# Two halves of an attention tile back to back, late probabilities behind q and k, and q and k scaled on ScalarE

### What is the reference?

```python
xn = _layernorm(x, axis=-1)
s = _L0_attn_ref(xn, Wq, Wk, Wv, Wo, q_norm_w, k_norm_w)   # below
g = _silu(_L0_ffn_ref(xn, w_gate, w_up, w_down))           # silu(gate) * up, then down
x = x + s * g
...
q, k = _rmsnorm(q, q_norm_w), _rmsnorm(k, k_norm_w)
scores = jnp.einsum('bkgqd,bksd->bkgqs', qg, k) / math.sqrt(HD)
bias = jnp.where(rel > 0, NEG_INF, slopes[:, :, None, None] * rel)
attn = jax.nn.softmax(scores + bias[None], axis=-1)
out = jnp.einsum('bkgqs,bksd->bkgqd', attn, v)
return out.reshape(b, s, H * HD) @ Wo.T
```

### What was edited?

VectorE's `low_att` follows `scale_att` directly, without the scaling of q and k and the first low half of probabilities between them. `scale_qk` moves to ScalarE, where it stands behind `high_att` and consists of five copies with a scale, one for each head, in place of one VectorE operation. In steps 2, 3 and 4 the high halves of the probabilities come on ScalarE behind q and k, the squares and v, and on VectorE their low halves come one by one behind the second and later bias operations.

```diff
--- before.py
+++ after.py
@@ -53,6 +53,7 @@
 BLOCKS, SQUARE = 4, 32
 LAG = 2
 HIGH_SLOTS = 4
+LANDS_LATE = range(LAG, LAG + 3)
 HOMES = 2 * TILES - 1
 HOME_AT = [HOMES - 1 - i if i % 2 else 0 for i in range(TILES)]
 PER_TURN = BLOCKS * BLOCKS * 16
@@ -544,6 +545,15 @@
                     act.wait_ge(v_split, tile(U, i) - VBUFS)
                 act.activation(v_nat[:, i % VBUFS, :], acc_of(i, first)[:, BANK + P:BANK + KV], ACT.Copy).then_inc(v_staged, 1)
 
+            def scale_qk(U, i, first):
+                t, acc = tile(U, i), acc_of(i, first)
+                act.wait_ge(rq_done, t)
+                act.wait_ge(summed, t)
+                for h in range(G + 1):
+                    ins = act.activation(qk[i % 2][:, h * P:(h + 1) * P], acc[:, h * P:(h + 1) * P], ACT.Copy,
+                                         scale=rq[:, i % 2, h:h + 1])
+                ins.then_inc(qk_done, 1)
+
             def high_q(U, i, first):
                 act.wait_ge(qk_full, 2 * tile(U, i) - 1)
                 act.activation(qT_hi[:, i % 2, :], acc_of(i, first)[:, 0:G * P], ACT.Copy).then_inc(qk_high, 1)
@@ -615,12 +625,15 @@
                 def step(U, i, first, last):
                     if not (first and i <= LAG):
                         high_att(U, i)
+                    N, n = U + (i + 1) // TILES, (i + 1) % TILES
+                    if not (last and i >= TILES - 1) and not (first and i == 0):
+                        scale_qk(N, n, first and n)
                     V, p = U - (i < LAG), (i - LAG) % TILES
                     highs = [] if i >= TILES + LAG or first and i < LAG else list(range(p + 1))
-                    for j in highs[:HIGH_SLOTS]:
-                        high_probs(V, p, j)
-                    highs = highs[HIGH_SLOTS:]
-                    N, n = U + (i + 1) // TILES, (i + 1) % TILES
+                    if i not in LANDS_LATE:
+                        for j in highs[:HIGH_SLOTS]:
+                            high_probs(V, p, j)
+                        highs = highs[HIGH_SLOTS:]
                     if not (last and i >= TILES - 1):
                         high_q(N, n, first and n)
                         if n:
@@ -638,6 +651,10 @@
                     if i == LAG:
                         high_o(U, 0, not first)
                         high_o(U, 1, not first)
+                    if i in LANDS_LATE:
+                        for j in highs:
+                            high_probs(V, p, j)
+                        highs = []
                     if i < TILES:
                         for h in range(G - 1):
                             exp(U, i, h)
@@ -671,6 +688,8 @@
                         if b == 0:
                             for t in range(FIRST_X[1], HT):
                                 high_x(b, t)
+                        scale_qk(U, 0, True)
+                        scale_qk(U, 1, True)
                         if b == 0:
                             act.wait_ge(wcol_done, 1)
                         high_q(U, 0, True)
@@ -738,14 +757,6 @@
                 chained(dve.scalar_tensor_tensor(out=aa, in0=aa, scalar=-1.25 / 0.375, in1=aa, op0=ALU.add, op1=ALU.mult), 8)
                 chained(dve.scalar_tensor_tensor(out=yy, in0=aa, scalar=1.875 / 0.375, in1=yy, op0=ALU.add, op1=ALU.mult), 9)
 
-            def scale_qk(U, i, first):
-                t, acc = tile(U, i), acc_of(i, first)
-                dve.wait_ge(rq_done, t)
-                dve.wait_ge(v_staged, t)
-                dve.tensor_tensor(out=qk[i % 2].rearrange("p (g n) -> p g n", g=G + 1),
-                                  in0=acc[:, 0:(G + 1) * P].rearrange("p (g n) -> p g n", g=G + 1),
-                                  in1=rq[:, i % 2, :].unsqueeze(2).to_broadcast([P, G + 1, P]), op=ALU.mult).then_inc(qk_done, 1)
-
             def low_q(U, i, first):
                 dve.wait_ge(qk_high, 2 * tile(U, i) - 1)
                 dve.tensor_tensor(out=qT_lo[:, i % 2, :], in0=acc_of(i, first)[:, 0:G * P], in1=qT_hi[:, i % 2, :].bitcast(F32),
@@ -876,17 +887,14 @@
                     if not (first and i <= LAG):
                         scale_att(U, i)
                     N, n = U + (i + 1) // TILES, (i + 1) % TILES
-                    if not (last and i >= TILES - 1) and not (first and i == 0):
-                        scale_qk(N, n, first and n)
+                    if not (first and i <= LAG):
+                        low_att(U, i)
                     V, p = U - (i < LAG), (i - LAG) % TILES
                     lows = [] if i >= TILES + LAG or first and i < LAG else list(range(p + 1))
-                    for j in lows[:1]:
-                        low_probs(V, p, j)
-                    if not (first and i <= LAG):
-                        low_att(U, i)
-                    for j in lows[1:HIGH_SLOTS]:
-                        low_probs(V, p, j)
-                    lows = lows[HIGH_SLOTS:]
+                    if i not in LANDS_LATE:
+                        for j in lows[:HIGH_SLOTS]:
+                            low_probs(V, p, j)
+                        lows = lows[HIGH_SLOTS:]
                     if first and i == 0:
                         early_norms(tile(U, 2))
                     if first and i == 1 and U == 0:
@@ -908,6 +916,10 @@
                         add_y(U, i, first)
                     for k in range(sooner, chunks):
                         bias(U, i, k)
+                        if i in LANDS_LATE and k:
+                            for j in lows[:1]:
+                                low_probs(V, p, j)
+                            lows = lows[1:]
                         h, part = divmod(k, HEAD_CHUNKS[i])
                         if part == HEAD_CHUNKS[i] - 1 and h >= 2:
                             turn_blocks(U, i, h - 2)
@@ -933,9 +945,7 @@
                         if b:
                             for t in range(HT, TILES):
                                 low_x(b, t)
-                        scale_qk(U, 0, True)
                         early_norms(tile(U, 1))
-                        scale_qk(U, 1, True)
                         if b == 0:
                             for t in range(FIRST_X[1], HT):
                                 low_x(b, t)
```

### What does the profiler show before the change?

The page is one execution under the profiler, slowest core; times in us unless marked ns, Lnnn a source line. Parts: engine busy times, 40 slices in busy tenths (PEclk is TensorE's granted clock), DMA queues, the critical chain, the costliest instruction groups (busy, mean ns, idle before and its releaser), DMA issues.

```text
span 2488.7 us, 36949 instructions
## 1 busy us (share of the span) xinstructions
PE 2278.0 (92%) x10928; PEld 1866.5 (75%) x10928; DVE 1780.1 (72%) x3788; ACT 1327.0 (53%) x3700; POOL 777.2 (31%) x2053
## 2 busy tenths in 40 slices
PE   6899899999999999799988999999999999997998
PEld 5777777777777877578877777777777778775887
DVE  5787878787879787832457878888888888886232
ACT  3555555565556565533345565656565656554333
POOL 1323223232332323234514242424242424230443
PEclk8999999999999999999999999999999999999999
DMA  2776957585758585843318667576668777658223
GB/s 90 123 105 92 137 91 133 93 124 103 120 102 122 108 119 105 137 109 127 132 49 124 116 112 111 110 112 122 104 127 102 128 103 131 99 95 143 90 95 108
DMA packets 432681, 277.08 MB, mean 111 GB/s; under 512 B 104672, under 2 KB 399712, under 8 KB 428512
## 3 DMA queue, kind: packets, MB, share of 16 engines
q1 hardware_dynamic: 432480, 274.72, 62.6%
HBM read 119.12 MB, written 4.46 MB: 50 GB/s over the span
## 4 chain that ended last, share of the span: by engine, by line
PE 40%; DVE 21%; SPq 16%; issue 8%; POOL 5%; DMA 5%; ACT 5%; ACTq 0%; DVEq 0%; POOLq 0%
SPq L272 15%; PE out_ps L413 11%; DVE probs L774 9%; PE out_ps L401 6%; PE score_ps L474 5%; DMA pT_lo<-probs 5%; PE qkv_ps L474 4%; DVE probs L785 4%; POOL qkv_lo L1023 4%; PE qkv_ps L364 2%; PE even_ps L490 2%; PE even_ps L364 2%; DVE pT_lo L797 2%; ACT pT_hi L570 2%; DVE y L821 1%
## 5 line engine op out<-in xcount | busy, mean ns | idle before, releaser
L562 ACT ACTIVATE probs<-probs,low_min 128x896 f32<-128x896 f32 (+7 forms) x512 | 396.2, 775 | 378.5 <-DVE low_min L774 374.3
L797 DVE TENSOR_TENSOR pT_lo<-pT_lo,pT_hi 128x512 fp32r<-128x512 f32 x576 | 383.8, 693 | 152.0 <-ACT pT_hi L570 152.0
L785 DVE STREAM_TRANSPOSE probs<-probs 128x896 f32<-128x896 f32 (+7 forms) x512 | 382.8, 761 | 8.9 <-ACT probs L562 7.1
L570 ACT ACTIVATE pT_hi<-pT_lo 128x512 fp32r<-128x512 f32 x576 | 324.3, 617 | 87.2 <-DMA pT_lo<-probs 62.7
L993 POOL TENSOR_SCALAR rs_x<-sq_sum 128x5 f32<-128x5 f32 x122 | 24.8, 203 | 1078.6 <-ACT natural L538 1066.2
L401 PE MATMUL out_ps<-pT_hi,kv_hi 128*128 128x512 f32 x576 | 241.0, 418 | 65.7 <-DVE pT_lo L797 61.8
L413 PE MATMUL out_ps<-o_hi,attT_hi 128*128 128x512 f32 x512 | 222.1, 434 | 84.4 <-DVE attT_lo L812 84.3
L575 ACT ACTIVATE attT_hi<-att 128x512 fp32r<-128x512 f32 x128 | 80.9, 632 | 327.1 <-DVE att L805 325.8
L401 PE MATMUL out_ps<-pT_hi,kv_lo 128*128 128x512 f32 x576 | 230.3, 400 | 0.0
L401 PE MATMUL out_ps<-pT_lo,kv_hi 128*128 128x512 f32 x576 | 230.0, 399 | 0.0
L413 PE MATMUL out_ps<-o_lo,attT_hi 128*128 128x512 f32 x512 | 207.8, 406 | 0.0
(11 more groups left out here) (201 smaller groups left out, 6108.8 us busy)
## 6 DMA issues: line engine op xcount, KB each, us to landing
qkv_raw<-w_ffn_dram SPq DMA_DIRECT2D x44, 768.0 KB, 4.4
att<-rec_out_at SPq DMA_DIRECT2D x128, 256.0 KB, 4.9
pT_lo<-probs SPq DMA_DIRECT2D x256, 128.0 KB
pT_lo<-probs SPq DMA_DIRECT2D x256, 112.0 KB
pT_lo<-probs SPq DMA_DIRECT2D x256, 96.0 KB
qkv_raw<-w_qkv_dram SPq DMA_DIRECT2D x15, 1536.0 KB
pT_lo<-probs SPq DMA_DIRECT2D x256, 80.0 KB
o_raw<-w_o_dram SPq DMA_DIRECT2D x16, 1024.0 KB, 7.2
```

Source lines behind the costliest of these rows:

```text
L562: act.activation(row, row, ACT.Exp, scale=-1.0, bias=low_min[:, i % 2, h, HEAD_CHUNKS[i] - 1:HEAD_CHUNKS[i]], accum_out=row_sum[:, i % 2, ...
L570: act.activation(pT_hi[:, n % HIGH_SLOTS, :], home(i, j).bitcast(F32), ACT.Copy).then_inc(probs_high, 1)
L785: dve.transpose(row, row).then_inc(probs_turned, 1)
L797: dve.tensor_tensor(out=home(i, j), in0=home(i, j).bitcast(F32), in1=pT_hi[:, n % HIGH_SLOTS, :].bitcast(F32), op=ALU.subtract).then_inc(p ...
```

### How long did it take before?

| what | value |
|---|---|
| time, median of 2 runs | 2504.85 us (2496.67 to 2513.03) |
| time of the profiled execution | 2490.62 us |
| span of the profiled execution | 2488.7 us |
| TensorE matmuls busy | 2278.0 us, 92% of the span |
| VectorE busy | 1780.1 us, 72% |
| ScalarE busy | 1327.0 us, 53% |
| GpSimd busy | 777.2 us, 31% |
| share of TensorE in the chain that ended last | 40% |
| share of VectorE in that chain | 21% |
| share of the transfers' issue on SyncE in that chain | 16% |

### What happened to the run time?

New time over old: 1.0075, so slower.

The changed kernel takes 2520.86 us (median of 43 runs, 2510.41 to 2534.34), the kernel before in the same rounds 2501.8 us (42 runs). The ratio is 1.0075, 95% interval 1.0062 to 1.0089: a small loss, and well outside the range that was forecast. The profiled execution after spans 2517.6 us, before 2488.7 us, so the two traces differ by 28.9 us. The granted clock of TensorE is 0.976 of full speed after and 0.969 before, and explains no loss.

The account below looks back on a forecast made before the run. The prediction took TensorE to bound the attention steps, with small gaps whose largest class was the projection's wait for the attention's low half. Sum: 2505 - 63 + 10 = 2452 us, range 2422 to 2490.

Parts of the forecast that it names:

- 63 us: TensorE's waits for the attention's low half: three quarters of 84.3 us in 61 waits taken away by the new order.
- in steps 2 to 4 late probabilities come behind q and k, where scores still cover them: ScalarE and VectorE, steps 2 to 4: late probabilities hidden under scores; part of the 63 us gain, no cost of its own.
- The 61.8 us I leave as they are: TensorE's waits for low halves of probabilities in the weighing: unchanged, at ends of long steps behind exponentials that aren't moved.
- 10 us: Charge for scaling on ScalarE: estimated 1 us behind `high_att`, mostly hidden; q and k turning slips, long steps' high halves later.
- The turning of q and k slips about as forecast: TensorE's turning, where VectorE comes late: a slip of some 0.4 us, within the 10 us charge.
- The way to the other side: ScalarE's added 1 us precedes q, k, scores in all 128 steps, transfers' wait only moves: about 2530 us; slower, chance 0.04.

### Why was the prediction wrong?

The forecast was 2452 us, 2% faster, with a range of 2422 to 2490; the kernel takes 2520.86 us, 0.75% slower (ratio 1.0075, interval 1.0062 to 1.0089).

**The gain was there, of about the size forecast, and for a simpler reason.** The prediction saw that TensorE waits for the attention's low half only because VectorE does a low half of probabilities first, and counted 63 us for taking that away with the late order's help. In the step that it read the low half of probabilities ends at 722.94 us, the attention's begins at 722.95 (start us, us, what; the transfer landed at 721.57 us, 721.59 is the start of ScalarE's copy):

```profile
722.25 0.69 DVE pT_lo L797
```

Moving that one operation ahead, with nothing else changed, gave 2458.41 us, a ratio of 0.9806, 49 us of 2502 (44 us by the medians). The late order added nothing to it: at the better of the two places that were tried, directly behind q and k, the changed kernel took 0.9932 of the kernel before, and 0.9892 with no late order at all.

**The step that failed: "in steps 2 to 4 late probabilities come behind q and k, where scores still cover them."** The scores cover the transfer, but not VectorE's work, and the sum has no term for that. Without the late order 13 of 16 steps 3 take 12.2 us and three take 13.1 to 18.1; with it 15 take 13.4 or 13.5 and one 16.2: the rare long wait is gone, and the usual step is 1.2 us longer. What covers work on VectorE is TensorE's projection and turning, during which VectorE stood idle for 0.70, 1.94 and 1.29 us in one step 4 of the changed kernel. The scores and biases are the opposite: TensorE's next score waits for a bias operation of VectorE to free one of three banks, so low halves of 0.69 us among the biases delay scores, weighing and the next step. In step 4 TensorE's waits for biases went from nothing to 16.5 us over all units, and the step from 14.59 to 16.03 us on average. In step 2 VectorE even waits 0.82 us for a high half, while a bias whose scores are ready stands behind it. By the Trainium skill (PSUM — Partial Sum Buffer, Engine vs sequencer instructions) the queues of ScalarE, VectorE and GpSimd are strictly first in, first out; this trace agrees, with those 0.82 us.

VectorE's timeline of that step 2 in the changed kernel (start us, us, line, operation, idle before it):

```profile
713.27 0.69 DVE L808 TENSOR_TENSOR pT_lo<-pT_lo,pT_hi 128x512 fp32r<-128x512 f32 x1 [0.82 <-ACT pT_hi L580]
713.88 0.61 DVE L785 CUSTOM_DVE_ANT_0 probs<-score_ps,rel_sb,slope 128x384 f32<-128x384 f32 x1
```

and TensorE, which has its last score done and waits 1.35 us to weigh:

```profile
712.42 0.33 PE L388 MATMUL third_ps<-kv_hi,qT_lo 128*128 128x384 f32 x1
714.11 0.47 PE L402 MATMUL out_ps<-pT_hi,kv_hi 128*128 128x512 f32 x1 [1.35 <-DVE pT_lo L808]
```

**This is the main cause of the loss.** With the late order taken out and all else left, the changed kernel went from 2520.86 to 2474.6 us, from 1.0075 to 0.9892 of the kernel before, 46 us. With the late halves left behind q and k but moved directly there, out of the biases and ahead of squares and output weights, it went to 0.9932. The late halves cost more than the other part that loses, the scaling on ScalarE, from either side (46 us against 34 taken out of the changed kernel, 33 against 22 added to the low half alone), but the 12 us between them are near the noise: the intervals without the one and without the other, 0.985 to 0.9934 and 0.9914 to 0.9964, overlap. No run separates VectorE's place from ScalarE's. In the trace a low half among the biases waits for its high half in step 2 only (13 times, 10.7 us), so that in steps 3 and 4 it is VectorE's place that costs; in step 2, which is 1.06 us longer than before, it can be both.

**"The 61.8 us I leave as they are"**, said of TensorE's waits for low halves of probabilities, was the same error seen from TensorE: they rose to 93.8 us, and fell to 63.9 us when the late order was taken out. The waits of the long steps were nearly untouched, as forecast (61.8 us in steps 6 and 7 before, 64.0 after); the new ones are mainly in steps 2 and 3.

**The scaling on ScalarE was charged too little: 10 us, measured 34.** With the scaling put back on VectorE the changed kernel went to 2489.2 us, 0.9939 (1.36% of 2502 us is 34 us). Without late halves the difference is smaller, 22 us (0.9892 with the scaling on ScalarE and 0.9806 without it, intervals that touch). The term was an estimated 1 us behind the attention's high half; the five pieces take 1.38 us: a copy with a scale for each partition takes 367 ns, where the squares, from which the estimate came, take 290 to 310, and one starts some 253 ns behind the other. ScalarE's row of one step 3 in the changed kernel:

```profile
718.12 1.38 ACT L553 ACTIVATE natural<-even_ps,rq 128x128 f32<-128x128 f32 x5
```

The Trainium skill (ScalarE: Activation LUTs, What ACT_TABLE_LOAD costs) has 186 ns plus 0.833 ns per element for such an instruction with a constant scale and bias and about 93 ns more for each operand that differs by partition: an estimated 293 and 386 ns for 128 elements, which the trace roughly bears out with 290 to 310 ns and 367 ns. With the 93 ns by which it has neighbours overlap, five would take an estimated 386 + 4 x 293 = 1558 ns by that page; the measured 1.38 us decides.

The turning of q and k slips about as forecast where VectorE comes late (by 0.28 and 0.54 us in a step 3 and a step 4 of one unit), but TensorE's waits for scaled q and k sum to 30.3 us, 22 more than the 8.2 of before. In step 6 the next unit's weights come later too; they stay later in part with the scaling back on VectorE (12.1 us of waits, 18.5 in the changed kernel, 6.1 before), so that wait is only partly ScalarE's. With the attention's low half moved ahead and nothing else changed it is 13.5 us already. The low half itself is dearer at its new place: in step 6 it takes 1.97 us on average in the changed kernel and 0.92 before, and all 33 of its 128 operations that take over 0.8 us run at the same time as an operation of GpSimd, the other 95 beside none. How much of that reaches the whole time was not measured.

**The way to the other side was named, but not for the right reason.** The prediction feared ScalarE's added work in front of q, k and scores, at 2530 us, and gave slower by over 2% a chance of 0.04; the time came out within 2%, for which it had 0.46. That 2530 us lies near the measured 2520.86 is luck, since 33 to 46 of the 67 us that were lost come from the late halves, which that fear does not price. With the old order of VectorE that fear is borne out and more: the scaling moved alone takes 2570.73 us, ratio 1.0284, since the attention's low half then waits for ScalarE's scaling through the probabilities (112.8 us of TensorE's waits for it, 84.3 before). In the changed kernel the attention's low half comes first, which cuts that path; the late halves cost more than the scaling there (46 us against 34).

**The sum by runs.** Attention's low half first: 0.9806 of the kernel before. With the scaling on ScalarE as well: 0.9892. With late halves on top, the change as a whole: 1.0075. By the other way, low half first and late halves without the scaling: 0.9939. The clock does not sort these kernels: the profiled executions of the fastest and of the slowest, 2458.41 and 2570.73 us by median, have the same granted clock, 0.970. What each of the two later parts costs depends on which comes first, but together they lose 67 us (1.0075 less 0.9806, of 2502) on top of a first part that won 49.

### What carries over to other kernels?

When work is moved off a wait in an in-order queue, look at what stands at the new place: a stretch in which the engine idles while another works takes it for nothing, a stretch in which the other engine waits for each of its results pays for it in full. Before moving work to an engine with a lower busy share, follow which chain goes through it at that point; ScalarE was busy 53% of the time and still stood between two halves of everything. Try the smallest part of a change alone: here the one operation moved ahead was worth 2%, and the rest of the change took it back.

### What did the runs show of the hardware that was not expected?

A ScalarE copy of 128x128 with a scale for each partition takes 367 ns (median), a square of the same size with a sum 290 ns before; five in a row take 1.38 us, so one comes 253 ns behind the other ((1380 - 367) / 4). One VectorE operation over the same 640 columns takes 810 ns. The dependent pair on two engines has a price of its own: with the attention's halves back to back VectorE sits idle for 89.3 us in all (128 times, some 0.7 us each, of which ScalarE's copy takes 0.63) for ScalarE's high half, which the scaling filled before:

```profile
DVE attT_lo L823 <- ACT attT_hi L585: 89.3, 128, 0.7
```

The same VectorE subtraction takes up to three times as long beside an operation of GpSimd (count, ns min/median/max; after, then before). The mean in the changed kernel is 915 ns: 33 operations take 0.89 to 2.09 us, each while GpSimd copies or subtracts, and the other 95, beside nothing of GpSimd's, take 0.69. That the one slows the other is read from this coincidence; no run tests it.

```profile
L823 DVE TENSOR_TENSOR attT_lo<-att,attT_hi x128: 691/693/2086, 74.6 to 2332.0; 128x512 fp32r<-128x512 f32 x128
L812 DVE TENSOR_TENSOR attT_lo<-att,attT_hi x128: 681/685/955, 80.9 to 2303.1; 128x512 fp32r<-128x512 f32 x128
```
